# Scans one group ahead, and the split of a result over two trips of the node loop

## The chip, the cores and the metric

The kernel runs on one core of a Trainium2 chip. The core has five engines that run their own instruction streams and wait for one another by semaphores: TensorE (matrix products, with weight loads shown as PEld), VectorE (DVE), ScalarE (ACT), GpSimd (POOL) and SyncE (SP). Transfers are issued by SP, ACT and POOL and run on 16 DMA engines. The metric is the device time of one execution in microseconds.

## The reference, cut to what matters

Two layers of a graph network act on 100000 nodes of 64 features and 50000 edges. The change touches the last stage, in which the second layer is added:

```python
seg_sum = segment_sum(edge_attr, src)          # 32 features, per source node
seg_max = where(cnt > 0, segment_max(edge_attr, src), 0)
seg_mean = seg_sum / maximum(cnt, 1)
h = concatenate([seg_sum, seg_max, seg_mean, u[batch]], axis=1)
x = x1 + relu(h @ W1 + b1) @ W2 + b2
# where x1 = x + neigh @ W_neigh + b_neigh + relu(layernorm(x)) @ W_self.T
# and neigh sums weight * relu(layernorm(x))[src] over the edges of each dst node
```

## The kernel before

Earlier stages compute the messages of the edges, sort them by destination, and sort the edge attributes by source into windows of 128 nodes. The stage of the change, the node loop, runs over `WG` = 98 groups of `GT` = 8 windows, so 1024 nodes a group. Within a group each engine has an order of work that is written out by hand; between engines only semaphores (the dictionary `w`, and `ln` for the layer norm) set the order. Each counts groups, so that `wait_ge(w["v"], g + 1)` means that group g has been done.

What one group g needs, in the order of its data:

- Loads: POOL loads attributes, slots and flags of group g (`load`, L1112 to L1122) once `pp` and `u` of group g-4 are signalled. SP loads 8 tiles of x (L1103) once the layer norm and `y` of group g-4 are done, and 8 chunks of messages (L1107). There are four buffers (`RING`) for each.
- Vector `permute` (L1136) makes a permutation matrix; TensorE `permute` (L1248) brings the attributes into order in PSUM and signals `pp`.
- Vector `scans` (L1145, L1146, L1148) makes running sums, maxima and means over the edges, and signals `u`.
- TensorE `hidden` (L1258) multiplies them with W1 and signals `z`; ScalarE `relu` (L1345) signals `hid`; TensorE `outer` (L1270) multiplies with W2 and signals `v_ps`.
- The result, 96 x 512 numbers, is split into three bf16 parts, alternately on two engines. Vector `value` (L1187) subtracts a constant, ScalarE `value_high` (L1357) rounds it to the first part, Vector `value_left` (L1193) takes the rest, ScalarE `value_mid` (L1361) rounds it to the second part, and Vector `value_low` (L1198) makes the third and signals `v`.
- TensorE `edges` (L1289) distributes the parts to the nodes with a one-hot matrix (`select`, L1154) and signals `o_ps`.
- Beside this there is the layer norm of the nodes: `centre` (L548 to L550), ScalarE's square (L568), `norm_sum` (L555), ScalarE's root (L572), `norm_scale` (reciprocal L560 and L563). It is transposed on TensorE by `turn` (L1299), evacuated on ScalarE by `turned` (L1350), and multiplied with W_self in `selves` (L1308). `picks` (L1164, L1166) on Vector and `neighbours` (L1279) on TensorE add the messages.
- Vector `finish` (L1179) adds x and signals `y`; `store` (L1339) writes the group out from ScalarE's queue.

`o_ps` of a group has two PSUM banks by turns; `v_sb`, `v_left`, `v_part`, `perm`, `sums`, `tops`, `means` and `hid` have one buffer.

Of the kernel before, what the change touches and what calls it, by code (L numbers as in the profile page):

```python
# [67 lines left out]
def graph_layers(nc, x, src, dst, attr, weight, w_neigh, b_neigh, w_self, u, w1, b1, w2, b2, out):  # L68
# [32 lines left out]
    with ctx:  # L101
# [984 lines left out]
        with nc.Block() as block:  # L1086
# [42 lines left out]
            def _(dve):  # L1129
# [9 lines left out]
                def scans(g):  # L1139
                    f = f_in[g % RING]  # L1140
                    data = ps[pp_bank][:, 0:2 * SL]
                    dve.wait_ge(w["pp"], g + 1)
                    if g >= 1:
                        dve.wait_ge(w["z"], g)
                    summed = own.note(nc.vector.tensor_tensor_scan(sums[:, :], f[:, 0, :], data, 0.0, ALU.mult, ALU.add))  # L1145
                    topped = own.note(nc.vector.tensor_tensor_scan(tops[:, :], f[:, 1, :], data, 0.0, ALU.min, ALU.max))  # L1146
                    dve.wait_ge(own.sem, summed)
                    nc.vector.tensor_tensor(means[:, :], sums[:, :], f[:, 2, :], ALU.mult).then_inc(w["u"], 1)  # L1148
                    dve.wait_ge(own.sem, topped)
# [51 lines left out]
                def bias_row():  # L1201
                    own(nc.vector.tensor_copy(bias_part[:, 0, :], biasb[:, :]))
                    own(nc.vector.tensor_tensor(bias_left[:, :], biasb[:, :], bias_part[:, 0, :], ALU.subtract))
                    own(nc.vector.tensor_copy(bias_part[:, 1, :], bias_left[:, :]))
                    own(nc.vector.tensor_tensor(bias_part[:, 2, :], bias_left[:, :], bias_part[:, 1, :], ALU.subtract))
                    for c in range(2):
                        own(nc.vector.memset(pick[c][CH:KC, :, :], 1.0))
                    for b in range(RING):
                        own(nc.vector.tensor_copy(chunk_p[b][CH:KC, :, :, :],
                                                  bias_part[CH:KC, :, :].unsqueeze(1).to_broadcast([1, GT, PARTS, D])))  # L1210
                    dve.sem_inc(w["bias"], 1)
# [4 lines left out]
                    norm_sum(dve, g, cn0 + g + 1)  # L1216
                norm_scale(dve, own, 0, cn0 + 1, None).then_inc(w["h"], 1)
                bias_row()
                for g in range(WG):
                    scans(g)  # L1220
                    if g + 1 < WG:
                        permute(g + 1)
                        norm_scale(dve, own, (g + 1) % 2, cn0 + g + 2, None).then_inc(w["h"], 1)
                    picks(g)
                    if g + 2 < WG:
                        centre(g + 2)
                    if g >= 1:
                        finish(g - 1)
                    select(g)
                    value(g)  # L1230
                    if g + 2 < WG:
                        norm_sum(dve, g % 2, cn0 + g + 3)
                    value_left(g)
                    value_low(g)
                finish(WG - 1)

            @block.tensor
            def _(pe):

                def permute(g):  # L1240
                    b = g % RING
                    pe.wait_ge(w["perm"], g + 1)
                    if g >= 1:
                        pe.wait_ge(w["u"], g)
                    for s in range(2):
                        for q in range(4):
                            k = 2 * q + s
                            last = nc.tensor.matmul(ps[pp_bank][DE * q:DE * q + DE, SL * s:SL * s + SL], a_in[b][0:SL, k, 0:DE],  # L1248
                                                    perm[:, SL * k:SL * k + SL], start=True, stop=True,
                                                    tile_position=(0, DE * q))  # L1250
                    last.then_inc(w["pp"], 1)

                def hidden(g):
                    pe.wait_ge(w["u"], g + 1)
                    pe.wait_ge(w["hT"], g + 1)
                    for j, part in enumerate((sums, tops, means)):
                        for q in range(4):
                            last = nc.tensor.matmul(  # L1258
                                ps[z_bank[q]][:, 0:2 * SL],
                                w1r[DE * q:DE * q + DE, j, :],  # L1260
                                part[DE * q:DE * q + DE, :],
                                start=(j == 0), stop=(j == 2), tile_position=(DE * q, 0))
                    last.then_inc(w["z"], 1)

                def outer(g):
                    pe.wait_ge(w["hid"], g + 1)
                    if g >= 1:
                        pe.wait_ge(w["v0"], g)
                    for k in range(GT):
                        last = nc.tensor.matmul(ps[v_bank][0:SL, D * k:D * k + D], hid[:, SL * k:SL * k + SL], w2_sb[:, :],  # L1270
                                                start=True, stop=True)
                    last.then_inc(w["v_ps"], 1)

                def neighbours(g):
                    b, c = g % RING, g % 2
                    pe.wait_ge(w["pick"], g + 1)
                    for k in range(GT):
                        for n in range(PARTS):
                            last = nc.tensor.matmul(ps[o_bank[c]][:, D * k:D * k + D], pick[c][0:KC, k, :], chunk_p[b][0:KC, k, n, :],  # L1279
                                                    start=False, stop=False)  # L1280
                    last.then_inc(w["picked"], 1)

                def edges(g):
                    c = g % 2
                    pe.wait_ge(w["sel"], g + 1)
                    pe.wait_ge(w["v"], g + 1)
                    for k in range(GT):
                        for n in range(PARTS):
                            last = nc.tensor.matmul(ps[o_bank[c]][:, D * k:D * k + D], sel[c][:, k, :], v_part[:, k, n, :],  # L1289
                                                    start=False, stop=(k == GT - 1 and n == PARTS - 1))  # L1290
                    last.then_inc(w["o_ps"], 1)

                def turn(g):
                    pe.wait_ge(w["h"], g + 1)
                    if g >= 1:
                        pe.wait_ge(w["hid"], g)
                        pe.wait_ge(w["hT"], g)
                    for k in range(4):
                        last = nc.tensor.transpose(hT_ps[:, k // 2, P * (k % 2):P * (k % 2) + P],  # L1299
                                                   h[g % 2][:, 2 * k:2 * k + 2, :].rearrange("p a c -> p (a c)"), ident[:, :])  # L1300
                    last.then_inc(w["hT_ps"], 1)

                def selves(g):
                    pe.wait_ge(w["hT"], g + 1)
                    if g >= 2:
                        pe.wait_ge(w["y"], g - 1)
                    for k in range(4):
                        nc.tensor.matmul(ps[o_bank[g % 2]][:, P * k:P * k + P], hT[g % 2][:, k, :], wsT2[:, :],  # L1308
                                         start=(k == 0), stop=False)

                permute(0)
                turn(0)
                selves(0)
                pe.wait_ge(w["bias"], 1)
                for g in range(WG):
                    hidden(g)
                    if g >= 1:
                        edges(g - 1)
                    if g + 1 < WG:
                        permute(g + 1)  # L1320
                        turn(g + 1)
                    outer(g)
                    if g + 1 < WG:
                        selves(g + 1)
                    neighbours(g)
                edges(WG - 1)

            @block.scalar
            def _(act):
# [35 lines left out]
                    norm_root(act, g, cn0 + g + 1)  # L1365
                turned(0)
                for g in range(WG):
                    relu(g)
                    if g + 1 < WG:
                        turned(g + 1)  # L1370
                    if g + 2 < WG:
                        norm_square(act, g % 2, cn0 + g + 3)
                    value_high(g)
                    if g + 2 < WG:
                        norm_root(act, g % 2, cn0 + g + 3)
                    value_mid(g)
                    if g >= 1:
                        store(g - 1)
                store(WG - 1)
                for b in range(RING):  # L1380
                    act.wait_ge(stored[b], 16 * (len(range(b, WG, RING)) + (b == (WG - 1) % RING)))
# [240 lines left out]
```

## Time and profile before

| | us |
|---|---|
| median of 3 runs | 2202.67 (2200.31 to 2206.0) |
| the profiled execution | 2200.52 |
| its span, first to last instruction | 2198.8 |

```profile
PE 1169.2 (53%) x13560; PEld 995.1 (45%) x13561; DVE 1600.2 (73%) x3454; ACT 515.5 (23%) x983; POOL 1096.3 (50%) x1407
...
PE   3555533000013333333477777777777777777775
PEld 2333322000012222222466766666676666766665
DVE  7999985000048877775688888888888888888886
ACT  2333321000001111111133332333333333323332
POOL 7777777777777777775422222222222222222220
PEclk7555555555555555555577777777777777777776
DMA  9600001000043333222655555555555555555551
```

The first line gives the busy time of each engine, its share of the span and its number of instructions. Below, the span is cut into 40 equal slices of some 55 us; a digit is the busy share of a slice in tenths, PEclk the granted clock of TensorE in tenths of full speed, DMA the mean busy share of the 16 DMA engines. The node loop is the right half, from slice 20 on, with Vector at 8 tenths and more and the clock at 7 tenths.

### The profile page before, as it was taken

The page shows a single profiled execution, that of the slowest core. Times are in us where ns is not written, and L with a number is a line of the kernel's source. Part 1 is how long each engine was busy: PE and PEld are TensorE (multiplying, and loading weights), DVE is VectorE, ACT ScalarE, POOL GpSimd, SP SyncE. Part 2 cuts the span into 40 slices and gives each one's busy share as a digit, 9 for nine tenths or more (in the row PEclk, how much of TensorE's full clock was granted, in tenths as well). Part 3 has the DMA queues.
Part 4 walks back from the last instruction along what each step waited for, and adds up shares of the span by engine and source line. Part 5 has one row for each costly group of instructions (what it writes and reads, how often), then busy time and mean ns, then how long its engine had stood idle before and what let it go on. Part 6 is the DMA issues. An engine that isn't in the chain of part 4 may idle for free. (4 is left out here: it accounts for less than half of the span.)

```text
span 2198.8 us, 37781 instructions
## 1 busy us (share of the span) xinstructions
PE 1169.2 (53%) x13560; PEld 995.1 (45%) x13561; DVE 1600.2 (73%) x3454; ACT 515.5 (23%) x983; POOL 1096.3 (50%) x1407
## 2 busy tenths in 40 slices
PE   3555533000013333333477777777777777777775
PEld 2333322000012222222466766666676666766665
DVE  7999985000048877775688888888888888888886
ACT  2333321000001111111133332333333333323332
POOL 7777777777777777775422222222222222222220
PEclk7555555555555555555577777777777777777776
DMA  9600001000043333222655555555555555555551
GB/s 271 94 14 14 14 16 55 13 14 13 14 113 104 97 97 90 65 71 64 128 124 120 123 123 119 126 118 124 122 120 119 126 119 126 119 126 119 120 122 33
DMA packets 405275, 203.86 MB, mean 93 GB/s; under 512 B 370375, under 2 KB 377799, under 8 KB 404407
## 3 DMA queue, kind: packets, MB, share of 16 engines
q1 hardware_dynamic: 254792, 93.02, 19.4%
q0 software_dynamic: 46976, 72.79, 14.3%
q10 hardware_dynamic: 103312, 35.54, 6.5%
q8 instruction: 111, 1.82, 0.4%
q14 instruction: 84, 0.69, 0.1%
HBM read 138.46 MB, written 62.73 MB: 92 GB/s over the span
## 5 line engine op out<-in xcount | busy, mean ns | idle before, releaser
L751 POOL DMA_INDIRECT xg_all<-in_x_dram,idx_src x391 | 391.4, 1001 | 120.1 <-issue 118.8
L757 POOL DMA_INDIRECT by_win<-rows,idx_win x391 | 380.3, 973 | 127.3 <-issue 127.0
L1117 POOL DMA_DIRECT2D rows<-by_win x98 | 52.1, 531 | 777.1 <-DVE arena L1148 756.4
L1258 PE MATMUL ps<-arena,w1r 32*128 32x192 f32 x2352 | 213.6, 524 | 266.4 <-DVE arena L1148 263.3
L578 PE MATMUL ps<-ident,h 128*128 128x128 f32 x196 | 54.6, 434 | 465.8 <-DVE h L563 465.8
L1258 PEld LDWEIGHTS ps<-arena,w1r 32*128 32x128 f32 x2352 | 164.1, 301 | 278.7 <-DVE arena L1148 275.3
L578 PEld LDWEIGHTS ps<-ident,h 128*128 128x128 f32 x196 | 35.0, 217 | 480.0 <-DVE h L563 473.9
L548 DVE TENSOR_REDUCE stat<-xg_all 128x8 f32<-128x512 f32 x49 | 33.4, 682 | 294.9 <-DMA xg_all<-in_x_dram,idx_src 293.8
L1122 POOL DMA_DIRECT2D rows<-flag_d x392 | 213.9, 553 | 13.4 <-issue 13.3
L568 ACT ACTIVATE sq<-xc 128x512 f32<-128x512 f32 x147 | 91.7, 624 | 437.2 <-DVE xc L550 437.2
L1270 PE MATMUL ps<-w_sb,arena 128*96 128x64 f32 x1568 | 188.0, 287 | 0.0
L1270 PEld LDWEIGHTS ps<-w_sb,arena 128*96 128x96 f32 x1568 | 186.6, 205 | 0.0
L1345 ACT ACTIVATE arena<-ps,hbias 128x768 f32<-128x768 f32 x98 | 88.3, 901 | 412.4 <-PE ps L1258 412.4
L1289 PEld LDWEIGHTS ps<-arena 96*128 96x128 bf16 x2352 | 126.0, 129 | 44.7 <-issue 44.7
L1289 PE MATMUL ps<-arena 96*128 96x64 bf16 x2352 | 140.1, 239 | 2.4 <-DVE arena L1198 2.4
L1308 PE MATMUL ps<-wsT,hT 128*128 128x128 f32 x784 | 139.8, 335 | 0.7 <-ACT hT L1350 0.7
L555 DVE TENSOR_REDUCE stat<-sq 128x8 f32<-128x512 f32 x147 | 99.4, 676 | 36.1 <-ACT sq L568 36.1
L1187 DVE TENSOR_TENSOR arena<-ps,c0b 96x512 f32<-96x512 f32 x98 | 67.3, 687 | 79.4 <-PE ps L1270 71.7
L1308 PEld LDWEIGHTS ps<-wsT,hT 128*128 128x128 f32 x784 | 124.4, 241 | 1.1 <-ACT hT L1350 1.1
L1166 DVE TENSOR_TENSOR arena<-iota_n,arena 96x1024 bf16<-96x1024 f32 x98 | 119.7, 1221 | 3.4
L958 PE MATMUL ps<-wn,hT 128*128 128x128 f32 x392 | 101.6, 441 | 33.7 <-ACT hT L593 33.7
L1154 DVE TENSOR_TENSOR arena<-iota_n,end_n 96x1024 bf16<-96x1024 f32 x98 | 119.1, 1215 | 0.0
(202 smaller groups left out, 2560.6 us busy)
## 6 DMA issues: line engine op xcount, KB each, us to landing
rows<-message SPq DMA_DIRECT2D x784, 36.4 KB, 2.0
rows<-flag_d POOLq DMA_DIRECT2D x392, 72.0 KB, 2.6
rows<-in_x_dram SPq DMA_DIRECT2D x97, 256.0 KB, 3.1
out_dram<-rows ACTq DMA_DIRECT2D x97, 256.0 KB, 2.8
message<-m_row SPq DMA_DIRECT2D x48, 388.0 KB, 2.4
zeros<-slot_d POOLq DMA_DIRECT2D x98, 144.0 KB, 2.9
by_win<-zeros ACTq DMA_DIRECT2D x12, 808.5 KB
arena<-by_win SPq DMA_DIRECT2D x7, 1386.0 KB, 9.1
```

The source lines that it names most:

```text
L555: nc.vector.tensor_reduce(stat[b][:, 3, :], sq[:, :, :], AX, ALU.add).then_inc(ln["summed"], 1)
L568: nc.scalar.activation(sq[:, :, :], xc[b][:, :, :], ACT.Square).then_inc(ln["squared"], 1)
L751: nc.gpsimd.indirect_dma_start(out=xg[g % RX][:, t % GT, :], out_offset=None, in_=x, in_offset=bass.IndirectOffsetOnAxis(ap=idx_src[:, t:t ...
L757: nc.gpsimd.indirect_dma_start(out=by_win, out_offset=bass.IndirectOffsetOnAxis(ap=idx_win[0:parts, t:t + 1], axis=0), in_=rows[0:parts, t ...
L958: last = nc.tensor.matmul(ps[1 + b][:, P * k:P * k + P], hT[b][:, k, :], wn2[:, :], start=True, stop=True)
L1122: pool.dma_start(f_in[b][DE * q:DE * q + DE, :, :], two.unsqueeze(0).to_broadcast([DE, 3, 2 * SL])).then_inc(a_loaded[b], 16)
L1154: nc.vector.tensor_tensor(sel[g % 2][:, :, :], iota_n[0:SL, :].unsqueeze(1).to_broadcast([SL, GT, P]), end_n[:, g * GT:g * GT + GT].unsque ...
L1166: nc.vector.tensor_tensor(pick[c][0:CH, :, :], iota_n[0:CH, :].unsqueeze(1).to_broadcast([CH, GT, P]), near[c][:, :].unsqueeze(2).to_broad ...
L1258: last = nc.tensor.matmul(ps[z_bank[q]][:, 0:2 * SL], w1r[DE * q:DE * q + DE, j, :], part[DE * q:DE * q + DE, :], start=(j == 0), stop=(j ...
L1270: last = nc.tensor.matmul(ps[v_bank][0:SL, D * k:D * k + D], hid[:, SL * k:SL * k + SL], w2_sb[:, :], start=True, stop=True)
L1289: last = nc.tensor.matmul(ps[o_bank[c]][:, D * k:D * k + D], sel[c][:, k, :], v_part[:, k, n, :], start=False, stop=(k == GT - 1 and n == ...
L1308: nc.tensor.matmul(ps[o_bank[g % 2]][:, P * k:P * k + P], hT[g % 2][:, k, :], wsT2[:, :], start=(k == 0), stop=False)
```

## The change

Vector's `scans` of group g+1 move from the start of trip g+1 into trip g, between `select(g)` and `norm_sum`, so ahead of `value(g)`. `value_left` and `value_low` of a group move from the end of its own trip into the next trip, on both sides of `picks`. TensorE's `permute(g+1)` moves ahead of `edges(g-1)`. On ScalarE `value_high(g)` becomes the last of its trip, `value_mid(g-1)` the first of the next, and the store of a group comes one trip later, ahead of the root. What is left over at both ends is written ahead of and behind the loops.

```diff
@@ Vector
                 bias_row()
+                scans(0)
                 for g in range(WG):
-                    scans(g)
                     if g + 1 < WG:
                         permute(g + 1)
                         norm_scale(dve, own, (g + 1) % 2, cn0 + g + 2, None).then_inc(w["h"], 1)
+                    if g >= 1:
+                        value_left(g - 1)
                     picks(g)
+                    if g >= 1:
+                        value_low(g - 1)
                     if g + 2 < WG:
                         centre(g + 2)
                     if g >= 1:
                         finish(g - 1)
                     select(g)
-                    value(g)
+                    if g + 1 < WG:
+                        scans(g + 1)
                     if g + 2 < WG:
                         norm_sum(dve, g % 2, cn0 + g + 3)
-                    value_left(g)
-                    value_low(g)
+                    value(g)
+                value_left(WG - 1)
+                value_low(WG - 1)
                 finish(WG - 1)
@@ TensorE
                     hidden(g)
+                    if g + 1 < WG:
+                        permute(g + 1)
                     if g >= 1:
                         edges(g - 1)
                     if g + 1 < WG:
-                        permute(g + 1)
                         turn(g + 1)
                     outer(g)
@@ ScalarE
                 for g in range(WG):
+                    if g >= 1:
+                        value_mid(g - 1)
                     relu(g)
                     if g + 1 < WG:
                         turned(g + 1)
                     if g + 2 < WG:
                         norm_square(act, g % 2, cn0 + g + 3)
-                    value_high(g)
+                    if g >= 2:
+                        store(g - 2)
                     if g + 2 < WG:
                         norm_root(act, g % 2, cn0 + g + 3)
-                    value_mid(g)
-                    if g >= 1:
-                        store(g - 1)
+                    value_high(g)
+                value_mid(WG - 1)
+                store(WG - 2)
                 store(WG - 1)
```

## Rows read from the trace of the kernel before

In the rows of stretches the columns are start and end, length, then the busy us (and instructions) of PE, PEld, DVE, ACT and POOL, the granted clock, the DMA share and GB/s.

**Rows 1.** Busy table by stretch: a long trip, a short one, the loop

```profile
1491.41:1504.17 12.76, 10.61 (x116) 9.62 (x116) 9.64 (x19) 3.54 (x6) 3.22 (x6) 0.60 0.52 119
1504.17:1514.85 10.68, 7.67 (x116) 6.81 (x116) 9.63 (x19) 3.54 (x6) 3.22 (x6) 0.84 0.53 114
...
1071.50:2174.10 1102.60, 839.04 (x11228) 755.02 (x11228) 931.55 (x1645) 342.50 (x580) 303.09 (x564) 0.75 0.53 119
```

**Rows 2.** Waits of the whole run: us in total, times, longest

```profile
DVE arena L1187 <- PE ps L1270: 71.7, 35, 2.2
DVE arena L1198 <- ACT arena L1361: 68.2, 98, 0.7
```

**Rows 3.** Timeline of Vector in the short trip: start us, duration us, what

```profile
1504.17 0.54 DVE L1145 TENSOR_TENSOR_SCAN arena<-rows,ps 128x192 f32<-128x192 f32 x1
...
1505.33 0.61 DVE L1136 TENSOR_SCALAR arena<-zeros,row_n 96x768 f32<-96x768 bf16 x1
...
1506.08 0.69 DVE L563 SCALAR_TENSOR_TENSOR h<-xc,stat 128x512 f32<-128x512 f32 x1
...
1506.69 0.16 DVE L1164 TENSOR_TENSOR arena<-rows,first_of 96x8 f32<-96x8 f32 x1
1506.88 1.22 DVE L1166 TENSOR_TENSOR arena<-iota_n,arena 96x1024 bf16<-96x1024 f32 x1
...
1508.02 0.67 DVE L548 TENSOR_REDUCE stat<-rows 128x8 f32<-128x512 f32 x1
...
1509.55 0.68 DVE L1179 TENSOR_TENSOR rows<-rows,ps 128x512 f32<-128x512 f32 x1
...
1510.14 1.22 DVE L1154 TENSOR_TENSOR arena<-iota_n,end_n 96x1024 bf16<-96x1024 f32 x1
...
1511.47 0.69 DVE L1187 TENSOR_TENSOR arena<-ps,c0b 96x512 f32<-96x512 f32 x1
...
1512.07 0.67 DVE L555 TENSOR_REDUCE stat<-sq 128x8 f32<-128x512 f32 x1
...
1512.85 0.69 DVE L1193 TENSOR_TENSOR arena<-arena 96x512 f32<-96x512 f32 x1
...
1514.23 0.69 DVE L1198 TENSOR_TENSOR arena<-arena 96x512 bf16<-96x512 f32 x1 [0.69 <-ACT arena L1361]
```

**Rows 4.** Timeline of TensorE in trips at the low clock

```profile
1081.36 1.44 PE L1279 MATMUL ps<-rows,arena 97*128 97x64 bf16 x24
...
1492.70 2.30 PE L1258 MATMUL ps<-arena,w1r 32*128 32x192 f32 x24 [3.02 <-DVE arena L1148]
...
1494.94 1.46 PE L1289 MATMUL ps<-arena 96*128 96x64 bf16 x24
...
1496.33 0.87 PE L1248 MATMUL ps<-arena,rows 96*32 96x96 f32 x16
...
1498.04 2.71 PE L1270 MATMUL ps<-w_sb,arena 128*96 128x64 f32 x16
...
1500.55 2.02 PE L1308 MATMUL ps<-wsT,hT 128*128 128x128 f32 x8
...
1502.36 0.96 PE L1279 MATMUL ps<-rows,arena 97*128 97x64 bf16 x24
```

**Rows 5.** Timeline of TensorE in the short trip

```profile
1511.27 1.11 PE L1308 MATMUL ps<-wsT,hT 128*128 128x128 f32 x8
```

**Rows 6.** The page's costliest groups: busy us, mean ns, idle us before them, releaser

```profile
L1345 ACT ACTIVATE arena<-ps,hbias 128x768 f32<-128x768 f32 x98 | 88.3, 901 | 412.4 <-PE ps L1258 412.4
```

**Rows 7.** Timeline of Vector at the end of the loop

```profile
2181.72 0.69 DVE L1187 TENSOR_TENSOR arena<-ps,c0b 96x512 f32<-96x512 f32 x1 [0.79 <-PE ps L1270]
...
2184.48 0.69 DVE L1198 TENSOR_TENSOR arena<-arena 96x512 bf16<-96x512 f32 x1 [0.70 <-ACT arena L1361]
...
2186.79 0.69 DVE L1179 TENSOR_TENSOR rows<-rows,ps 128x512 f32<-128x512 f32 x1 [1.62 <-PE ps L1289]
```

**Rows 8.** The page's DMA issues: operation, count, KB each, us to landing

```profile
rows<-in_x_dram SPq DMA_DIRECT2D x97, 256.0 KB, 3.1
```

## The prediction

> **What bounds the kernel now.** I read the page's busy shares first, then the busy table over stretches, the waits of the whole run, and last the timeline of Vector and TensorE over three neighbouring trips of the node loop. The loop is the half of the run that the change touches: from the first scan to the last it takes 1102.60 us, 97 trips of 11.37 us [rows 1]. In it Vector is busy 931.55 us, 84%, while TensorE (839.04), ScalarE (342.50) and GpSimd (303.09) have more room and the DMA engines stand at 0.53 [rows 1]. So Vector comes nearest to the bound. What it does not use is seen in the two kinds of trip: 10.68 us with a granted clock of 0.84 and 12.76 us with 0.60; its busy time is 9.63 and 9.64 us in both [rows 1]. The trips differ only in what Vector waits for. The waits name two places: `value` (L1187) waits for the output products (L1270), 71.7 us in 35 trips, so 2.05 us in one trip of three, and `value_low` (L1198) waits for ScalarE's middle part, 68.2 us in all 98, 0.70 us each [rows 2]. Behind both lies one round inside a trip: scans, hidden products, ReLU, output products, value, high, left, mid, low. TensorE on its side pauses 3.02 us until the next scans are done [rows 4].
>
> **What Vector would need without waits.** I take starts, not durations, since a 0.69 us operation is followed by the next after 0.61 us. From [rows 3]: the three scan instructions 1.16 (1504.17 to 1505.33), `permute` and reciprocal 0.75, scale 0.61, near 0.19, pick 1.14, the three of `centre` 1.53, `finish` 0.59, `select` 1.14 (taken as pick, same size and 1.22 us long; its own 1.33 to the next start contains a wait), `value` 0.60, `norm_sum` 0.60 (taken as its neighbours of the same size), left and low 0.61 each (as scale). Sum 9.53 us. No instruction is added or removed on any engine, nor a byte of DMA; only the order changes, so 9.53 is the floor of a trip.
>
> **The change, part by part.** I count a new trip from the start of `permute(g+1)` on Vector. Slots: permute 0, scale 0.75, left(g-1) 1.36, near 1.97, pick 2.16, low(g-1) 3.30, centre 3.91, finish(g-1) 5.44, select 6.03, scans(g+1) 7.17, norm_sum 8.33, value(g) 8.93, end 9.53.
>
> *The split over two trips.* left can start 1.38 us after the start of value (1511.47 to 1512.85, high lies between) and low 1.38 us after the start of left [rows 3]. In the new order value is 0.60 before the trip's start, so left could start at 0.78 and has its slot at 1.36: 0.58 to spare. low could start at 2.74 and has its slot at 3.30: 0.56 to spare. The 0.70 us wait goes, and so do the short ones before left and before value (1511.47 against a free slot at 1511.28). ScalarE's ReLU now stands behind value_mid, at 2.74, and with its 0.90 us [rows 6] ends at 3.64, before the output products can want it. If `picks` did not cover the middle part, each trip would pay up to 0.56 more.
>
> *edges and finish.* Here a new wait can come. `finish(g-1)` needs `edges(g-1)`, and that now waits on TensorE for the low part of the same trip. Low ends at 3.30+0.69 = 3.99. At the end of the run, where nothing else stands between, finish starts 1.62 us after low's end (2184.48+0.69 to 2186.79) [rows 7]. Here that is 5.61, where the slot is 5.44: 0.17 us of wait with edges at half clock, none when they run at full. Trip: 9.70 (from 9.53). Behind the waiting finish stand select, the scans and value; turn, outer, selves and neighbours stand behind edges on TensorE.
>
> *Scans ahead of the results.* The scans of g+1 need `permute(g+1)` on TensorE, which is why that is moved ahead of edges: it directly follows hidden(g), both finished before low in a trip at full clock. hidden(g+1) is released at 8.33+0.08 and no longer makes TensorE stand still, since TensorE arrives there after neighbours(g). value(g) at 8.93 (9.10 with the wait) needs outer(g): edges from 4.14, then 1.39 + turn 0.91 + outer 2.51 at half clock gives 8.95. So value's 2.05 us wait goes even in a trip at half clock, with about 0.15 to spare.
>
> *TensorE's own sum.* At half clock, start to start: hidden 2.24, edges 1.39, permute and turn 1.71, outer 2.51, selves 1.81 (to 1502.36), neighbours 1.44 [rows 4]. Sum 11.10 us, which is more than 9.70. At full clock selves last 1.11 instead of 2.02 [rows 4, 5], a factor of 0.55, so the whole would be about 6.1 us (an estimate from this factor). At full clock TensorE has done permute(g+2), which needs Vector's permute at 0.61, by about 1.2 of a trip and waits for low until 4.14; that pause of 2.9 us is about as long as the present 3.02. After such pauses the clock falls now. So I don't expect the low level to vanish. What it costs is carried to the next trip: if all of TensorE's round from edges at 4.14 runs at half clock, the next edges starts at 4.14+11.10 = 15.24, that is 5.54 of the next trip, ends after 1.39 at 6.93, and finish starts at 6.96 instead of 5.61: 1.35 us more. Now one trip in three runs at 0.60 [rows 1]; I take one in three again. Trip: 9.70 + 1.35/3 = 10.15 us.
>
> The Trainium skill, "TensorE: Matmul & The Clock Gate", in Part 1 ("What's actually happening"), says: "the default state is throttled, and activity releases the throttle". Weighed against [rows 1], where the clock is 0.84 in trips with 3 us of pause, that speaks for fewer low stretches once the work is packed into 9.7 us instead of 11.37. With none, the trip would be 9.53; this is the first rival.
>
> *Transfers.* The load of x for a group still waits for finish four groups back and must land before centre two groups ahead. From finish to the next trip's centre it was 10.68-1.53 = 9.15 us [rows 1, 3]; now it is 9.70-5.61+3.91 = 8.00, of which finish itself takes 0.68. The rows land in 3.1 us (median) [rows 8], so some 4.2 us are to spare. The store comes later in the order (g-2 instead of g-1), with four buffers behind it. Chunks and flags are loaded several trips ahead. All cost nothing, the DMA share rising from 0.53 to about 0.6.
>
> **Ends of the loop.** The first scans (1.16) stand ahead of trip 0; trip 0 has no left, low and finish: 9.53-1.22-0.59 = 7.72. Trip 96 has no norm_sum: 0.6 less. Trip 97: left at 0.8, near and pick, low at 2.74, finish(96) at 2.74+0.69+1.62 = 5.05, select 5.64, value at 6.8 to 7.5, say 7.0; then as now 2.76 to low and 2.31 to the last finish [rows 7]: 12.1.
>
> **Sum.** Start of the last finish: 1071.5 + 1.2 + 7.7 + 96 x 10.15 - 0.6 + 12.1 = 2066.3. It was 2186.8. Gain 120.5 us. The profiled execution took 2200.5 us, so it becomes 2080. The median of the runs shown is 2202.7, 2.2 above; I predict **2082 us**, a ratio of 0.945.
>
> **The rivals.**
> *Full clock throughout.* Trips of 9.53: 96 x 0.62 = 59.5 us less, 2022. For it: the shorter, denser trip. Against it: a pause of 2.9 us is left, like the one before which the clock falls now. Half way to it, with low stretches that only fall on edges and outer and never run into the next trip, trips are 9.70: 43 us less, 2039. Together 0.25.
> *More low stretches.* Two trips in three pay the 1.35: trips of 10.60, 2125, chance 0.17. In the extreme TensorE runs at half clock always and its own 11.10 and 0.15 of start become the trip, 11.25 us: 2188, faster by 0.7%. Against it: a TensorE that never pauses is just what follows the low stretches in the present trips before they end. Chance 0.03.
> *Slower: the rows of x come late.* The place is centre(g+2), behind which Vector's finish, select and scans stand. Its price is the whole lateness in every trip. It needs a landing of over 7.3 us to begin, and of over about 9.0 us (7.3+1.7) to make a trip longer than the present 11.37; at 9.5 us trips are 9.70+2.2 = 11.9 and the time is 2082 + 96 x 1.75 = 2250. For it: the transfers of 11.4 us now fall into about 10. Against it: 3.1 us to landing and DMA engines half idle. Chance 0.05.
> *It doesn't do what it says.* The split's slots could slip (left or low waits for ScalarE after all, because its queue holds turned, square and store ahead of high), and the trip stays near 11.3: 2200, chance 0.05.
>
> **How the numbers follow.** Likeliest case 0.45, 2082, with its own range of 2055 to 2105 (the low stretches hit one trip in five to one in two). The range of 8 in 10 reaches over the 9.70 case and part of the 9.53 one on one side and over two in three on the other: 2026 to 2140. A measurement can tell 0.3%, about 7 us, from no change: faster is 0.45+0.25+0.17+0.03 = 0.90; the case of the slipped slots falls mostly within it, 0.04, and the rest of it with the late rows is slower, 0.06.
>
> **What would show it.** Right: low's wait for mid and value's wait for outer are gone from the waits; a new wait of finish (L1179) for edges, 0.1 to 0.2 us in most trips and about 1.5 in some; left and low without idle; TensorE's pause stands before edges (released by low), not before hidden; Vector's busy share in the loop at 0.93 to 0.97; trips of 9.7 and 11.1. Wrong: Vector idle before left or low with ScalarE as releaser; idle before centre with a DMA as releaser; value still waiting for outer; a granted clock of 0.5 in most trips, or of 1.0.

## The result and the profile after

The changed kernel takes 2023.21 us (median of 8 runs, 2020.67 to 2024.64), the kernel before 2201.9 us in the same measurement: a ratio of 0.9185, 95% interval 0.9175 to 0.9195. I had forecast 2082 us, 0.945, with a range from 2026. The direction was right, but the gain is half as large again as forecast, and the time lies outside the range. The profiled execution has a span of 2019.9 us.

The busy table of the loop from its first scans to its last, of the changed kernel, with the columns of [rows 1]:

```profile
1068.80:1992.10 923.30, 725.28 (x11197) 673.21 (x11198) 906.88 (x1641) 337.63 (x578) 322.17 (x564) 0.83 0.61 141
```

Against the third line of [rows 1], Vector does the same work (1641 operations against 1645) in 923.30 instead of 1102.60 us: it is 98% busy instead of 84%. Its busy time is 906.88 against 931.55 us, since two operations without a wait between them overlap by some 0.08 us (1612.10 + 0.68 against the next start, 1612.69, below), and busy time counts the overlap once. TensorE's busy time falls by 114 us with nearly the same products, since the granted clock rises from 0.75 to 0.83. It does not reach 1.0.

The waits of the whole run, changed kernel, as in [rows 2]; new lines of code move TensorE's lines down by 6 and ScalarE's by 7, so L1276 is outer, L1295 edges, L1368 mid:

```profile
PE ps L1295 <- DVE arena L1198: 184.2, 94, 2.9
...
DVE rows L1179 <- PE ps L1295: 4.1, 3, 1.6
...
DVE arena L1187 <- PE ps L1276: 0.8, 1, 0.8
DVE arena L1198 <- ACT arena L1368: 0.7, 1, 0.7
```

The 71.7 us of value and the 68.2 us of low are down to 0.8 and 0.7, one wait each, at the end of the loop. TensorE's pause has moved: it is now released by low (L1198), ahead of edges. Finish, for which I expected a new wait, has 3 that the profile lists, the ones of the loop's end; its short waits of 0.17 us, seen below, are not in the list.

One trip of Vector in the changed kernel, from value to value, to be read against [rows 3]:

```profile
1612.10 0.68 DVE L1187 TENSOR_TENSOR arena<-ps,c0b 96x512 f32<-96x512 f32 x1
1612.69 0.60 DVE L1136 TENSOR_SCALAR arena<-zeros,row_n 96x768 f32<-96x768 bf16 x1
...
1614.06 0.68 DVE L1193 TENSOR_TENSOR arena<-arena 96x512 f32<-96x512 f32 x1
...
1615.99 0.68 DVE L1198 TENSOR_TENSOR arena<-arena 96x512 bf16<-96x512 f32 x1
...
1618.12 0.68 DVE L1179 TENSOR_TENSOR rows<-rows,ps 128x512 f32<-128x512 f32 x1
...
1619.85 0.54 DVE L1145 TENSOR_TENSOR_SCAN arena<-rows,ps 128x192 f32<-128x192 f32 x1
...
1621.61 0.68 DVE L1187 TENSOR_TENSOR arena<-ps,c0b 96x512 f32<-96x512 f32 x1
1627.80 0.69 DVE L1179 TENSOR_TENSOR rows<-rows,ps 128x512 f32<-128x512 f32 x1
```

No line has a wait behind it. The trip from value to value is 1621.61 - 1612.10 = 9.51 us, against 9.53 of the sum of slots. With permute (1612.69) as zero, left stands at 1.37, low at 3.30, finish at 5.43 and the scans at 7.16, each within 0.02 of its forecast slot. The finish of the trip after (1627.80) is 9.68 us behind the one at 1618.12: that is the trip of 9.70 with edges at half clock. The mean of 40 trips between the values at 1602.59 and 1984.80 is 9.555 us.

TensorE in the changed kernel, the trip of that longer finish and the two around it (L1264 hidden, L1254 permute, L1295 edges, L1276 outer, L1314 selves, L1285 neighbours):

```profile
1616.82 0.86 PE L1295 MATMUL ps<-arena 96*128 96x64 bf16 x24 [1.89 <-DVE arena L1198]
...
1626.33 1.44 PE L1295 MATMUL ps<-arena 96*128 96x64 bf16 x24 [2.92 <-DVE arena L1198]
...
1628.46 2.71 PE L1276 MATMUL ps<-w_sb,arena 128*96 128x64 f32 x16
1630.97 1.86 PE L1314 MATMUL ps<-wsT,hT 128*128 128x128 f32 x8
1632.66 0.91 PE L1285 MATMUL ps<-rows,arena 97*128 97x64 bf16 x24
1633.50 1.26 PE L1264 MATMUL ps<-arena,w1r 32*128 32x192 f32 x24
1634.69 0.54 PE L1254 MATMUL ps<-arena,rows 96*32 96x96 f32 x16
1636.02 0.86 PE L1295 MATMUL ps<-arena 96*128 96x64 bf16 x24 [0.79 <-DVE arena L1198]
```

This is where my forecast failed. The clock still falls around edges, after a pause of 2.92 us. But it is back at neighbours (0.91 us, against 1.44 at half clock in [rows 4]), and hidden and permute run at full (1.26 and 0.54 us, against 2.30 and 0.87). The low stretch makes TensorE late by some 2.1 us, and the next pause shrinks from 2.92 to 0.79 us. Edges starts 1636.02 - 1626.33 = 9.69 us after the one before: on time for Vector.

Not every low stretch is so short. Between 1080 and 1980 us outer takes 2.1 us or more in 54 of the 92 trips whose products are all recorded, and in 14 trips of some 95 the stretch goes on over neighbours (1.49 us) into hidden (1.32 to 1.89 us). Permute takes 0.54 us in every one. One of the three longest, and the finish behind it:

```profile
1521.15 1.44 PE L1295 MATMUL ps<-arena 96*128 96x64 bf16 x24 [2.93 <-DVE arena L1198]
...
1529.03 1.77 PE L1264 MATMUL ps<-arena,w1r 32*128 32x192 f32 x24
...
1531.20 0.87 PE L1295 MATMUL ps<-arena 96*128 96x64 bf16 x24
...
1532.14 0.68 DVE L1179 TENSOR_TENSOR rows<-rows,ps 128x512 f32<-128x512 f32 x1
```

Here the pause is used up. Edges starts 10.05 us after the one before, 0.36 us later than low would have let it (low ends at 1530.69, and edges starts 0.15 us behind low where it waits for it). Finish still has its slot, 9.51 us behind the one before: it stands 1.30 us behind the start of edges in a trip without a wait (1616.82 to 1618.12) and needs 0.91 (1582.43 to 1583.34 in the kernel with 88 products, below), so 0.39 us are to spare.

### The profile page after: what moved, and what is told of

The parts are those of the page before. It is cut to its first block and busy times, and to the rows that moved or that the text cites. A ratio compares the mean times of both kernels' runs of the same rounds, so it can differ in the third digit from the quotient of the medians.

```text
span 2019.9 us, 37877 instructions
## 1 busy us (share of the span) xinstructions
PE 1055.5 (52%) x13560; PEld 913.6 (45%) x13561; DVE 1577.4 (78%) x3454; ACT 512.1 (25%) x983; POOL 1112.6 (55%) x1407
## 5 line engine op out<-in xcount | busy, mean ns | idle before, releaser
L548 DVE TENSOR_REDUCE stat<-xg_all 128x8 f32<-128x512 f32 x49 | 33.4, 681 | 292.6 <-DMA xg_all<-in_x_dram,idx_src 291.5
L1276 PE MATMUL ps<-w_sb,arena 128*96 128x64 f32 x1568 | 211.6, 311 | 0.0
L1276 PEld LDWEIGHTS ps<-w_sb,arena 128*96 128x96 f32 x1568 | 211.0, 228 | 0.0
L568 ACT ACTIVATE sq<-xc 128x512 f32<-128x512 f32 x147 | 91.7, 624 | 435.2 <-DVE xc L550 435.2
L1295 PE MATMUL ps<-arena 96*128 96x64 bf16 x2352 | 100.9, 206 | 184.2 <-DVE arena L1198 184.2
L1295 PEld LDWEIGHTS ps<-arena 96*128 96x128 bf16 x2352 | 90.1, 106 | 202.3 <-issue 201.7
L1314 PE MATMUL ps<-wsT,hT 128*128 128x128 f32 x784 | 140.7, 337 | 0.7 <-ACT hT L1357 0.7
L1264 PE MATMUL ps<-arena,w1r 32*128 32x192 f32 x2352 | 130.0, 352 | 3.2 <-issue 3.1
L555 DVE TENSOR_REDUCE stat<-sq 128x8 f32<-128x512 f32 x147 | 99.8, 679 | 35.9 <-ACT sq L568 35.9
L1314 PEld LDWEIGHTS ps<-wsT,hT 128*128 128x128 f32 x784 | 127.3, 246 | 1.1 <-ACT hT L1357 1.1
L420 ACT ACTIVATE hist<-ps 32x256 f32<-32x256 f32 x196 | 73.0, 373 | 184.3 <-PE ps L373 182.5
L1357 ACT ACTIVATE hT<-ps 128x512 f32<-128x512 f32 x98 | 58.5, 597 | 209.4 <-PE ps L1305 209.4
L958 PEld LDWEIGHTS ps<-wn,hT 128*128 128x128 f32 x392 | 87.2, 327 | 53.3 <-ACT hT L593 53.3
```

The lines of the kernel that those rows point to most:

```text
L555: nc.vector.tensor_reduce(stat[b][:, 3, :], sq[:, :, :], AX, ALU.add).then_inc(ln["summed"], 1)
L568: nc.scalar.activation(sq[:, :, :], xc[b][:, :, :], ACT.Square).then_inc(ln["squared"], 1)
L958: last = nc.tensor.matmul(ps[1 + b][:, P * k:P * k + P], hT[b][:, k, :], wn2[:, :], start=True, stop=True)
L1264: last = nc.tensor.matmul(ps[z_bank[q]][:, 0:2 * SL], w1r[DE * q:DE * q + DE, j, :], part[DE * q:DE * q + DE, :], start=(j == 0), stop=(j ...
```

## The experiments

The times of before in the measurements below were 2201.5 to 2203.6 us. Several kernels fill TensorE's pauses with products whose result nobody reads:

```python
def filler(n, bank):
    for _ in range(n):
        nc.tensor.matmul(ps[bank][:, 0:P], identb[:, :], identb[:, :], start=True, stop=True)
```

### The scans alone

From the kernel before:

```diff
+                scans(0)
                 for g in range(WG):
-                    scans(g)
...
                     select(g)
+                    if g + 1 < WG:
+                        scans(g + 1)
                     value(g)
@@ TensorE
                     hidden(g)
+                    if g + 1 < WG:
+                        permute(g + 1)
                     if g >= 1:
                         edges(g - 1)
```

> Only the scans move: scans(g+1) stands between select(g) and value(g), and TensorE's permute(g+1) ahead of edges(g-1); the split stays at the end of its own trip. Theory A (the trip is Vector's 9.53 us plus the waits that the order leaves): value no longer waits for outer, which at half clock ends about 5.1 us into the trip where value's slot is 7.1; the waits of low (0.70) and left (0.1) for ScalarE stay. Trips of 10.3 us, 2100 us. Theory B (a good part of the gain is TensorE's clock, released by the split): value still waits in some trips, 2130 us or more.

Measured: 2111.4 us, ratio 0.9589 (0.9573 to 0.9605). Its waits:

```profile
DVE arena L1198 <- ACT arena L1364: 68.1, 98, 0.7
...
DVE arena L1187 <- PE ps L1272: 0.7, 1, 0.7
```

Value's wait is gone with the scans alone, and low's stays whole. Outer takes 2.1 us or more in 46 of 94 trips of this kernel, in 30 of 92 of the kernel before, so it is not that the low stretches had gone. The place of the scans (with TensorE's permute ahead of edges) removes the wait for outer, and it is worth 91 us. Theory A holds; the split is not needed for that part. The granted clock in the loop (1100 to 1950 us) is 0.82, almost that of the full change.

### The split alone

From the changed kernel: scans(g) at the head of their own trip, TensorE's permute behind edges, and only left, low, mid, high and the store in their new places.

```diff
-                scans(0)
                 for g in range(WG):
+                    scans(g)
...
                     select(g)
-                    if g + 1 < WG:
-                        scans(g + 1)
```

> Only the split is spread over two trips; scans(g) stay at the start of trip g and TensorE's permute behind edges. Theory A: low's slot ends 5.15 us into the trip, so outer ends at 8.4 (TensorE at full clock) or 10.9 (half clock), and value's slot is 8.93: no wait in trips at full clock, about 2 us in trips whose outer runs at half clock. With half clock in every other trip 2110 us, with none 2025 us. Theory B (the split alone carries the gain): 2030 us or less.

Measured: 2127.5 us, ratio 0.9666 (0.9650 to 0.9682), worth 74 us. Its waits:

```profile
DVE stat L555 <- ACT sq L568: 85.3, 104, 1.2
DVE arena L1187 <- PE ps L1274: 37.8, 54, 2.2
...
DVE arena L1198 <- ACT arena L1365: 0.7, 1, 0.7
```

The mirror image: low waits no more, value still does, 0.7 us in 54 trips. Theory A's estimate with half clock in every other trip was 2110 us; the measured time is 17 us above. And a second wait is there, which the estimate did not have: `norm_sum` (L555) waits for ScalarE's square (L568), 85.3 us in 104 waits instead of 36.1 in 51 in the kernel before, so some 49 us more, in the loop. The way to it in a trip at half clock (L1303 is turn, L1354 `turned`):

```profile
1606.18 0.60 ACT L1354 ACTIVATE hT<-ps 128x512 f32<-128x512 f32 x1 [3.81 <-PE ps L1303]
...
1607.33 0.69 DVE L555 TENSOR_REDUCE stat<-sq 128x8 f32<-128x512 f32 x1 [1.17 <-ACT sq L568]
1608.69 0.69 DVE L1187 TENSOR_TENSOR arena<-ps,c0b 96x512 f32<-96x512 f32 x1 [0.68 <-PE ps L1274]
```

The square stands behind `turned` on ScalarE, which waits for TensorE's late turn. With the scans ahead of norm_sum this wait is covered too, so their new place covers two waits and not one. Together the two parts gain 91 + 74 = 165 us, the whole change 179 us: the split is worth 88 us where the scans have moved (2111.4 to 2023.2) and 74 where they have not.

### TensorE's permute back behind edges

From the changed kernel:

```diff
                     hidden(g)
-                    if g + 1 < WG:
-                        permute(g + 1)
                     if g >= 1:
                         edges(g - 1)
                     if g + 1 < WG:
+                        permute(g + 1)
                         turn(g + 1)
```

> The changed kernel with one edit undone: TensorE's permute(g+1) stands behind edges(g-1) again. Theory A: scans(g+1) at 7.2 us into the trip find it ready even at half clock (6.3); outer ends up to 0.8 us later, which reaches value's slot only in trips at half clock: 2023 to 2045 us. Rival: the place of permute is what lets the scans stand ahead, then scans wait 1 us or more a trip and the time is over 2100 us.

Measured: 2059.4 us, ratio 0.9361 (0.9343 to 0.9380), 36 us slower than the change and outside both expectations. The scans don't wait, so the rival falls. The wait is at value:

```profile
DVE arena L1187 <- PE ps L1276: 23.3, 41, 0.6
```

In two TensorE lines of this kernel, edges and the products behind it in a trip at half clock, the reason is seen:

```profile
1600.31 1.10 PE L1295 MATMUL ps<-arena 96*128 96x64 bf16 x24 [3.38 <-DVE arena L1198]
1601.34 0.87 PE L1254 MATMUL ps<-arena,rows 96*32 96x96 f32 x16
```

Permute now stands between low and value, the one stretch of TensorE's round that Vector is near to, and it runs at half clock, 0.80 us to the next start. Outer ends that much later, value waits 0.6 us, where in the changed kernel outer ends 0.13 us ahead of it (1628.46 + 2.71 to 1631.30). And the pause ahead of edges is longer, 3.38 instead of 2.92 us, with the clock at 0.78 in the loop instead of 0.83. I had put the cost at up to 22 us; so moving permute, which I costed only as what makes the scans possible, is worth 36 of the 179 us.

### The kernel before with TensorE's pause filled

```diff
                     neighbours(g)
+                    if g + 1 < WG:
+                        filler(36, z_bank[0])
```

> The kernel before, with 36 bf16 products of 128 x 128 in each trip behind neighbours(g), in TensorE's pause; their result is never read. Theory A (before, only the trips with the low clock under outer are long): with the pause filled the clock stays at 1.0 in the loop, value's 71.7 us of waits go and the time falls to about 2125 us, no further, as the 0.70 us wait and the round through the scans stay. If the clock is not what made the long trips, the time stays at 2200 us or rises by the products that hidden must wait for.

Measured: 2120.0 us, ratio 0.9629 (0.9613 to 0.9645). The waits of value and low:

```profile
DVE arena L1198 <- ACT arena L1367: 68.2, 98, 0.7
...
DVE arena L1187 <- PE ps L1270: 8.4, 10, 0.9
```

The granted clock between 1100 and 1950 us is 0.97 and value waits 8.4 us instead of 71.7. So in the kernel before, the long trips came from the low clock, and 82 us could be had by 3500 products that do nothing. The change gets this part by its order, without lifting the clock to full.

### The changed kernel with its pause filled

```diff
                     if g >= 1:
+                        pe.wait_ge(w["v0"], g)
+                        filler(32, v_bank)
                         edges(g - 1)
```

> The changed kernel with 32 bf16 products of 128 x 128 ahead of edges(g-1), in TensorE's pause, so that its clock stays at 2.4 GHz; their result is never read. Theory A (the low stretches that are left cost nothing, as the pause ahead of edges takes up their lag): the time stays within 5 us of the changed kernel's 2023. Theory B (of the prediction's step that a low stretch runs into the next trip): what it still costs comes back, 2005 us or less.

Measured: 2018.1 us, ratio 0.9167 (0.9155 to 0.9180), against 0.9185 (0.9175 to 0.9195) of the change. With the granted clock at 1.00 between 1100 and 1950 us, the gain is at most some 5 us, and the intervals overlap. In the profiled executions the stretch from the first to the last scans is 919.1 us instead of 923.3. So the low stretches of the changed kernel cost about 4 us, where my forecast had given them 96 x (0.17 + 0.45) = 60 us. Theory B, my own step, falls.

### TensorE made late by added products

The same products behind neighbours(g), in every third trip of the changed kernel, 44 and 88 of them:

```diff
                     neighbours(g)
+                    if g % 3 == 0 and g + 1 < WG:
+                        filler(44, z_bank[0])      # 88 in the second kernel
```

> The changed kernel with 44 bf16 products of 128 x 128 (0.055 us each in the filled kernel, so 2.4 us) behind neighbours(g) in every third trip: TensorE reaches hidden(g+1) that much later. Theory A (lag up to the pause of 2.9 us is free): TensorE is through with permute at 3.1 us of the trip, before low at 3.99, and the time stays at 2023 us. Theory B (TensorE's lag reaches Vector through hidden and the scans at once): 33 x 2.4 = 80 us more.

> The same with 88 products, 4.85 us. Theory A: edges starts at 5.5 us of the trip instead of 4.14, finish waits 0.9 us in every third trip, 30 us more in all; where a low stretch of 2.5 us falls into the same trip, 3.4 us, so 30 to 112 us more than 2023. Theory B: 33 x 4.85 = 160 us more.

Measured: 2031.6 us (ratio 0.9230, 0.9216 to 0.9244) with 44, 2099.0 us (0.9538, 0.9524 to 0.9553) with 88. That is 8 us and 76 us more than the changed kernel's 2023, for some 80 and 160 us of added work. The waits of finish, first with 44 and then with 88, and below them the timeline of the kernel with 88:

```profile
DVE rows L1179 <- PE ps L1295: 14.4, 10, 1.6
```

```profile
DVE rows L1179 <- PE ps L1295: 77.5, 35, 4.0
```

```profile
1568.41 0.86 PE L1295 MATMUL ps<-arena 96*128 96x64 bf16 x24 [1.96 <-DVE arena L1198]
...
1574.17 1.49 PE L1285 MATMUL ps<-rows,arena 97*128 97x64 bf16 x24
1575.47 5.37 PE L1319 MATMUL ps<-identb 128*128 128x128 bf16 x88
...
1582.43 0.87 PE L1295 MATMUL ps<-arena 96*128 96x64 bf16 x24
...
1583.34 0.69 DVE L1179 TENSOR_TENSOR rows<-rows,ps 128x512 f32<-128x512 f32 x1 [4.04 <-PE ps L1295]
...
1612.83 0.69 DVE L1179 TENSOR_TENSOR rows<-rows,ps 128x512 f32<-128x512 f32 x1 [0.87 <-PE ps L1295]
```

A lag of 2.4 to 2.55 us is nearly free, one of 5.0 us is not (44 and 88 products, start to start). The wait of 0.87 us is a trip at full clock, as worked out (0.9). The wait of 4.04 us is one in which a low stretch and the added products meet: edges starts 14.02 us after the last one where 9.51 are free, and finish waits for the difference less the 0.39 us that it has to spare (the profile counts 0.08 less, from the end of the operation ahead). This is the mechanism that I had forecast for one trip in three, a lag carried through hidden to finish; it exists, but it needs a lag of more than the pause and what finish has to spare, 2.92 + 0.39 = 3.3 us, and the low stretches of the change stay below, the longest by almost nothing.

### Vector's work cut

From the changed kernel, `select` is left out from the third group on and only its semaphore is raised, so this kernel puts the edges' results at wrong nodes.

```diff
                 def select(g):
+                    if g >= 2:
+                        dve.sem_inc(w["sel"], 1)
+                        return
```

> The changed kernel without Vector's select from the third group on (the one-hot matrices of the first two groups stay in place, so the edges' results go to wrong nodes): 96 operations of 1.14 us less. Theory A (a trip is Vector's own 9.53 us): with TensorE at full clock the trip falls to 8.39 and the time to 1914 us; where outer runs at half clock it ends at 8.95 with value's slot at 7.8, so up to 1.1 us come back in those trips: 1914 to 1965 us. Rival (TensorE's round already sets the trip): less than 30 us are gained.

Measured: 1937.0 us, ratio 0.8784 (0.8760 to 0.8807), 86 us less than the change of the 109 taken out. Vector sets the trip. What is next late, in trips with a low stretch, is norm_sum for the square (8.8 us more than in the kernel before) and value again (14.8 us in 34 trips):

```profile
1622.40 0.69 DVE L1190 TENSOR_TENSOR arena<-ps,c0b 96x512 f32<-96x512 f32 x1 [0.48 <-PE ps L1279]
```

### Part of the split on GpSimd

From the changed kernel `value_low` goes to GpSimd, behind the issue of a load that now stands one group further ahead; in the second kernel value_left goes there too, and the loads behind both; the third is the second with 24 products in the pause ahead of edges.

```diff
@@ GpSimd
-                for g in range(WG):
+                for g in range(RING + 1):
                     load(g)
+                for g in range(WG):
+                    if g + RING + 1 < WG:
+                        load(g + RING + 1)
+                    value_low(g)          # nc.gpsimd.tensor_tensor
```

> The changed kernel with value_low on GpSimd instead of Vector (GpSimd issues the loads of one group further ahead first, then makes the low part). Theory A (Vector sets the trip): Vector has 8.92 us a trip. If GpSimd's operation takes about 1 us, low ends about 4.0 us into the trip, edges at full clock at 5.0, finish's slot is 4.83: trips of 9.1, 1985 us. If it takes 2 us, finish waits 1.2 us and the time is 2070 us or more. Rival (GpSimd's operation slows Vector's own): Vector's operations get longer than in the changed kernel.

> The same with value_left and value_low both on GpSimd, its loads behind them. Vector has 8.31 us a trip. With 1 us an operation: left 0.8 to 1.8 us into the trip, mid to 2.5, low to 3.6, edges to 4.5 at full clock and 5.1 at half, finish's slot 4.22: trips of 8.7 to 9.2, 1945 to 1995 us. With 2 us an operation edges ends 2 us later and the time is 2100 us.

> The same with 24 bf16 products of 128 x 128 in TensorE's pause ahead of edges, their result never read. If low stretches of the clock now cost something, since trips are shorter and value's slot is earlier, this is 20 us or more below the kernel without them; if they don't, it is the same within 5 us.

Measured: 2054.3 us (0.9324, 0.9308 to 0.9339), 2091.5 us (0.9494, 0.9478 to 0.9510) and 2076.1 us (0.9423, 0.9408 to 0.9439). All are slower than the change. GpSimd's operation takes 1.46 us where Vector's takes 0.68; finish waits for edges in all 98 trips. In the second and third kernel two such operations of 1.6 us lie in the round. The products of the third take 15 us off, between the two marks that I had set (20 or more, 5 or less), and lift the granted clock only from 0.83 to 0.90 (1100 to 1950 us). So the low clock costs at least a part there; finish still waits 54.5 us in 98 trips, where it waited 72.3. The first kernel's timeline:

```profile
1604.33 1.48 POOL L1127 TENSOR_TENSOR arena<-arena 96x512 bf16<-96x512 f32 x1
...
1605.42 0.41 DVE L549 TENSOR_SCALAR stat<-stat 128x8 f32<-128x8 f32 x1
```

So the last kernel leaves value_low on GpSimd and takes away the wait: finish(g-1) behind select(g), and the pause filled.

```diff
@@ Vector
+                    select(g)
                     if g >= 1:
                         finish(g - 1)
-                    select(g)
@@ TensorE
                     if g >= 1:
+                        pe.wait_ge(w["v0"], g)
+                        filler(32, v_bank)
                         edges(g - 1)
```

> value_low on GpSimd as in the run before (its operation takes 1.46 us there), finish(g-1) behind select(g) on Vector, and 32 bf16 products of 128 x 128 in TensorE's pause, their result never read. Theory A: low ends about 4.4 us into the trip, edges at full clock at 5.4, finish's slot is now 6.0, so it no longer waits; Vector has 8.92 us and 0.23 for the operation (L549) that waits for GpSimd's: trips of 9.15, 1990 us. Rival (what GpSimd costs Vector is more than what it takes off): 2023 us or more.

Measured: 1995.7 us, ratio 0.9058 (0.9043 to 0.9073), below the change's 0.9185 (0.9175 to 0.9195) by 1.4%. It leaves nothing out. The wait of finish, and the scans of two trips in the timeline:

```profile
DVE rows L1188 <- PE ps L1296: 6.6, 6, 3.5
```

```profile
1607.32 0.54 DVE L1154 TENSOR_TENSOR_SCAN arena<-rows,ps 128x192 f32<-128x192 f32 x1
...
1616.47 0.54 DVE L1154 TENSOR_TENSOR_SCAN arena<-rows,ps 128x192 f32<-128x192 f32 x1
```

A trip is 9.15 us, as worked out from 8.92 and 0.23; a few are longer, by finish's 6.6 us and 2.3 us of value. How much of it is due to the later finish and how much to the products was not tried apart.

## Why the prediction was right and wrong

- *What bounds the kernel, and the floor of 9.53 us.* Right: the trip without waits measures 9.51 us, and cutting Vector's work cuts the time. Summing starts instead of durations was what made it exact.
- *The split: left and low find their slots with 0.5 us to spare.* Right; apart from the loop's end, neither waits. Alone it is worth 74 us, with the scans moved 88.
- *Scans ahead: value's wait goes even at half clock.* Right, and worth 91 us alone. Missed inside it: the scans also cover norm_sum's wait for the square, which the split alone would bring (49 us). Missed too: permute's move was taken as a mere condition. It takes 0.8 us at half clock out of the stretch between low and value, where only about 0.15 us were to spare, and undoing it costs 36 us.
- *Edges and finish: 0.17 us in a trip with edges at half clock.* The size is right, 9.68 us in such a trip. How often was wrong: the sum charged it to all 96 trips. Between 1080 and 1980 us 23 trips pay it, one in four, and the mean trip, 9.555 us, has 0.045 us above 9.51.
- *TensorE's own sum: a lag of 1.35 us in one trip of three.* This step failed. It took the whole round of 11.10 us at half clock, from edges through hidden to permute, because [rows 1] had one trip in three at 0.60, and a second edges at half clock behind it. In the changed kernel no round is low throughout. Low stretches are in more than half of the trips, but most end before neighbours and make TensorE 0.8 to 2.3 us late, which the pause of 2.9 us that I had myself worked out takes up. The 14 that reach hidden end there; the longest take 10.05 us from edges to edges, and the edges behind them run at full clock. That none reached finish is close: the longest leave it 0.03 us of its 0.39. The term measured zero. With the 0.17 above, (10.15 - 9.555) x 96 = 57 of the 60 us by which the sum missed the last finish (2066.3 forecast, 2006.4 measured); the rest is the loop's start, 1068.8 instead of 1071.5 us.
- *The ends of the loop.* The last trip took 12.5 us (from 1993.9, 0.60 behind the start of value(96), to the last finish) against 12.1. Trip 96 lacks centre as well as norm_sum, which the sum left in, and finish waits 1.04 us there: it is 8.51 us long, against 9.55 - 0.6.
- *Transfers.* Right that they cost nothing, as nothing in the loop waits for them. x now lands in 3.6 us (median) instead of 3.1, so 3.7 us are to spare and not 4.2.
- *The rival "full clock throughout", 2022 us,* gave the measured time, but not by its mechanism: the clock is 0.83. The filled kernel shows that full clock is worth only 4 to 5 us more. The case "low stretches never run into the next trip" is close to the one that happened (they run into hidden, but never delay finish); I priced it at 9.70 a trip and 2039 us because of the same overcharge of 0.17. The sentence of the Trainium skill, "TensorE: Matmul & The Clock Gate" (Part 1), that activity releases the throttle, goes with what was measured: 0.75 to 0.83 with the denser order, 0.97 and 1.00 with the pauses filled.
- The low end of the range, 2026, stood on half of the way to the 9.53 case. The floor came out within 0.02 us, and most of what stood above it was a lag that had a pause to fall into; the range should have reached the floor. The likeliest case's own low end, 2055, does not follow from its terms either: one trip in five gives 9.97 us a trip and 2065.
- *The signs.* Low's and value's waits went and the pause moved, as said. Finish's new wait came in one trip in four and not in most, the one of about 1.5 us never, and Vector is busy 98% of the loop, above the 93 to 97.

Still open is why the clock is back before neighbours in most trips here, and why in three of ten trips of the kernel before it stayed low from hidden through selves. The runs show where the stretches lie, not what sets them.

## What to carry to other kernels

When one engine sets the trip, put the instructions of its order so that each answer from another engine has a slot's worth of other work ahead of it, and sum the starts of its operations for the new trip. A second engine's slow stretch costs only what exceeds its pause in the same trip: compare lag with pause before charging it, and look for the part of its round (here low to value) in which there is no pause. A pause filled with idle products is a quick test of how much of a time is due to TensorE's clock.

## What the runs showed of the hardware

With a GpSimd operation on 96 x 512 numbers in flight (1604.33 to 1605.81), Vector's L549 on 128 x 8 numbers takes 0.41 us, where it takes 0.17 in the changed kernel, and ends with it, at 1605.83. Between 1080 and 2000 us it takes 0.41 or 0.42 us in 90 of 95 trips. The reduce ahead of it (L548) is as long as before. The Trainium skill, "GPSIMD Engine Reference", in "1. Specifications", calls GpSimd's SBUF interfaces shared with VectorE, with contention for Vector instructions in a 2-port mode or with two SBUF inputs. The rows fit as far as they go: L549 was held 0.24 us, the reduce was not. They don't show in which mode L549 ran.

Products of 128 x 128 in bf16 take 0.057 us each at full clock (88 in 5.01 us, 1605.25 to 1610.26 in the kernel with 88), and 3500 of them in an otherwise idle pause made the kernel before 3.7% faster.
